# Two attention layers on eight cores: another order for the opening maxima, for V's second half and for the key differences

## The chip, the cores and the metric

The kernel runs on the 8 cores of one Trainium2 chip. Each core computes one image of the batch of 8 and the cores exchange nothing. A time is the device time of the slowest core, in microseconds (us). Names of engines: PE is TensorE's matmul stream and PEld its weight loads, DVE is VectorE, ACT is ScalarE, POOL is GpSimd, and SP is the engine that issues the DMAs.

## What is computed

x has 8 images of 512 channels with 32x32 = 1024 positions. Two layers follow each other. Each is attention with 8 heads of 64 channels:

```
layer 0: qkv = w_qkv x;  a = softmax(q^T k / 8) over keys;  o = w_proj (v a^T)
         x1 = groupnorm(o; 8 groups) * gamma + beta + x
layer 1: h = groupnorm(x1; 8 groups) * norm_w + norm_b;  qkv = qkv_w h + qkv_b
         y = x1 + proj_w (attention as above) + proj_b
```

All of it is in float32. The kernel reaches this accuracy with f16 matmuls: an operand is split in a high f16 part and a low f16 part (the rounding rest), and each product is three matmuls, high by high, high by low and low by high.

## The kernel before, in words

**Units of work.** The 8 heads are handled as 4 pairs; the two heads of a pair (h = 0 and 1) lie on the two halves of the 128 partitions, so their matmuls use 64 rows of PE each. Within a head the 1024 queries are handled in two halves of 512. A layer is 68 steps: step S computes the scores of one tile of 128 keys by 512 queries for head 0, and for head 1 the tile of four steps before (`LAG = 4`), so steps 0 to 3 and 64 to 67 have one head only. A pair takes 16 steps.

**A step on PE** (`attend` in `block.tensor`, `scores` at L723): the scores of step S into one of two PSUM bank pairs (`s_bank`); one group of maxima (L641); what `PRE[S]` lists; two key tiles of sums (`add_sum`, L752 to L756, from step 7 on); in each fourth step from step 2 a transpose of the row maxima (L648); a second group of maxima if there is one; what `POST[S]` lists. ACT takes the exponential of the scores twice, into `p_f32` (L1009) and, rounded, into `p_hi` (L1012), and between the two it empties a bank that a product of the next pair has filled ("late" evictions). POOL forms `p_lo`. DVE reads the maxima (L1155 for two banks, L1157 for one), forms the low parts of the next pair, moves the shifts and divides.

**Maxima and shifts.** Before a head's scores for a half of the queries can be used, the maximum over all keys is needed for each query. For it PE multiplies the high parts alone (64 rows, 512 columns, into `m_bank`, two banks) and DVE reduces each bank over the columns. After eight such tiles DVE joins the maxima, PE transposes them, DVE scales them into `shift_rows` and a DMA of 1 KB that SP issues (`place_shift`, L438) puts them as one row into `q_shift`. They enter the scores as a fourth pass, of a matmul with `k_shift`, in the first two key tiles of a half; that pass waits for the DMA in the first.

**Products of the next pair.** `("qk", p, b)` is 12 matmuls of 512 columns: b = 0 and 1 are the halves of the queries, 2 and 3 those of the keys. Half of the 12 are issued in `POST[S]` and half in `PRE[S + 1]`, and the bank (`g_bank`) is emptied late in step S + 1. `QK_STEPS` sets S. Keys are written by ACT twice (`k_f32`, L990, and `k_hi`, L991), and then DVE makes `k_lo`, `k_gap`, `k_step` in `split_keys` (L1108): four operations for the first half of the keys, three for the second. Differences of keys that lie 256 columns apart replace all key tiles but the first two, so that a score in PSUM is carried on from the step before the last.

**The opening of a layer** computes q, k and v of pair 0. The order of PE is in `open_layer`: Q0 and K0 over the four channel tiles, then in layer 0 K1 (12 matmuls), four single maxima alternating with the four parts of Q1 (3 matmuls each), four more maxima alternating with the four quarters of V's first half (12 matmuls of 128 columns each, L789). Layer 1 has V's first half ahead of K1 and the maxima between the parts of K1 and Q1. Then, in both layers, 24 of the 48 matmuls of V's second half, `("v", L, 0, 1)`, the transpose of the first maxima, an early group of two maxima, the other 24 matmuls, and a second early group. ACT and DVE empty that half at the end of their own `open_layer`. The key differences of the opening are POOL's in both kernels (L540 to L551). In layer 0 DVE also makes the low parts of pair 1's weights in it, after groups 5, 6, 8 and 9 (`OPEN_WEIGHT_MAXIMA`). SP's queue holds, in order, the shift of (0, 0), in layer 0 two loads of 768 KB for layer 1 (`load_next`, L453), of which the second waits for the last of these low parts, and then all further shifts.

## Time and profile before

| | |
|---|---|
| three timed runs | 512.16, 513.04, 513.07 us; median 513.04 |
| profiled execution, its own time | 511.95 us |
| its span on the slowest core, core 2 | 510.4 us |
| spans of the eight cores | 508.6 to 510.4 us, mean granted clock 0.970 to 0.977 |
| busy of the span | PE 92%, PEld 52%, DVE 64%, ACT 68%, POOL 63% |
| chain that ended last | PE 67%, DVE 12%, issue 8%, ACT 8%, POOL 4% |

Busy shares are of the span. The granted clock is the share of TensorE's full speed: 1.00 is 2.4 GHz and 0.50 is 1.2 GHz. "Idle before" is the time an engine stood still ahead of a row, with what ended it. Matmuls overlap, so the time of one (380 ns for 512 columns) is longer than the distance to the next (216 ns).

### The profile page before, as it was taken

To read this page: it belongs to the slowest core of one execution; us is meant where nothing else is said; L and a number is where in the kernel's file an instruction comes from. 1 tells how busy PE (TensorE), PEld (TensorE's weight loads), DVE (VectorE), ACT (ScalarE), POOL (GpSimd) and SP (SyncE) were. 2 spreads that over 40 slices of the span, in tenths; PEclk is the share of its full clock that TensorE was granted. 3 is DMA by queue.
4 is the path that set the end of the run, shared out by engine and by line. 5 is a ranking of instruction groups with operands and counts; after the bars stand their busy time and mean duration, and the time that the engine had idled before them with its cause. 6 is when DMAs were issued, how large, how long until landed. Compare 5 with 4: busy or idle time off the path is not lost.

```text
span 510.4 us, 14965 instructions; the slowest of 8 cores (508.6 to 510.4 us)
## 1 busy us (share of the span) xinstructions
PE 469.6 (92%) x5721; PEld 265.5 (52%) x5721; DVE 325.4 (64%) x520; ACT 346.9 (68%) x458; POOL 320.9 (63%) x292
## 2 busy tenths in 40 slices
PE   7976889989999899899989868999999999999997
PEld 4431247545764466555464312476457554665554
DVE  3773576687877776855588644766676668664034
ACT  5643477867787878994547333779877868889730
POOL 2442368766877778994014533587768777989910
PEclk9986899999999999999999878999999999999999
DMA  7740000000011001000000100000000010000004
GB/s 216 238 127 0 0 1 3 3 3 1 8 59 41 6 5 60 3 3 3 1 1 2 43 0 0 3 2 3 1 2 4 3 42 1 3 3 1 3 22 145
DMA packets 8277, 13.59 MB, mean 27 GB/s; under 512 B 912, under 2 KB 5264, under 8 KB 8208
## 3 DMA queue, kind: packets, MB, share of 16 engines
q1 hardware_dynamic: 8208, 12.63, 8.2%
q8 instruction: 48, 0.79, 0.6%
q14 instruction: 21, 0.17, 0.1%
HBM read 10.50 MB, written 2.10 MB: 25 GB/s over the span
## 4 chain that ended last, share of the span: by engine, by line
PE 67%; DVE 12%; issue 8%; ACT 8%; POOL 4%; DVEq 0%; ACTq 0%; POOLq 0%
PE g_bank L628 18%; PE s_bank L723 13%; PE m_bank L641 7%; PE o_bank L752 5%; DVE maxes L1155 5%; PE s_bank L662 4%; PE o_bank L756 4%; PE o_bank L754 3%; POOL p_lo L527 3%; PE s_bank L766 2%; PE m_bank L662 2%; ACT p_hi L1012 2%; DVE w_lo L1094 2%; DVE k_step L1108 2%; ACT k_hi L991 1%
## 5 line engine op out<-in xcount | busy, mean ns | idle before, releaser
L527 POOL TENSOR_TENSOR p_lo<-p_f,p_hi 128x512 f16<-128x512 f32 x252 | 296.2, 1208 | 112.7 <-ACT p_hi L1012 112.2
L1155 DVE TENSOR_REDUCE maxes<-m_bank 128x2 f32<-128x1024 f32 x116 | 141.8, 1223 | 72.8 <-PE m_bank L641 72.8
L1009 ACT ACTIVATE p_f<-s_bank 128x1024 f32<-128x1024 f32 (+1 forms) x136 | 134.0, 985 | 77.1 <-PE s_bank L723 75.3
L1012 ACT ACTIVATE p_hi<-s_bank 128x1024 f16<-128x1024 f32 (+1 forms) x136 | 133.9, 985 | 0.0
L752 PEld LDWEIGHTS o_bank<-v,p_hi 128*128 128x128 f16 x960 | 86.9, 97 | 43.9 <-issue 41.5
L752 PE MATMUL o_bank<-v,p_hi 128*128 128x65 f16 x960 | 100.1, 195 | 6.5 <-POOL p_lo L527 4.9
L754 PE MATMUL o_bank<-v,p_hi 128*128 128x64 f16 x960 | 99.5, 193 | 0.0
L756 PE MATMUL o_bank<-v,p_lo 128*128 128x65 f16 x960 | 99.0, 193 | 0.0
L641 PE MATMUL m_bank<-k_hi,q_hi 64*128 64x512 f16 x256 | 68.4, 391 | 25.5 <-DVE maxes L1155 24.7
L754 PEld LDWEIGHTS o_bank<-v,p_hi 128*128 128x128 f16 x960 | 87.9, 99 | 2.4
L756 PEld LDWEIGHTS o_bank<-v,p_lo 128*128 128x128 f16 x960 | 88.0, 97 | 0.0
L723 PE MATMUL s_bank<-q_hi,k_lo 64*128 64x512 f16 x256 | 53.1, 382 | 0.0
L723 PE MATMUL s_bank<-q_hi,k_step 64*128 64x512 f16 x192 | 53.0, 392 | 0.0
L723 PE MATMUL s_bank<-q_lo,k_step 64*128 64x512 f16 x192 | 51.5, 382 | 0.0
L641 PEld LDWEIGHTS m_bank<-k_hi,q_hi 64*128 64x128 f16 x256 | 18.6, 95 | 60.2 <-issue 48.7
L628 PE MATMUL g_bank<-w_hi,x_hi 128*128 128x128 f16 x224 | 39.1, 220 | 0.5 <-DVE o_lo L1141 0.5
L628 PE MATMUL g_bank<-x_hi,w_hi 128*128 128x512 f16 x96 | 39.1, 407 | 0.0
L628 PE MATMUL g_bank<-w_hi,x_lo 128*128 128x128 f16 x224 | 39.0, 219 | 0.0
L628 PE MATMUL g_bank<-w_lo,x_hi 128*128 128x128 f16 x224 | 39.0, 219 | 0.0
L628 PE MATMUL g_bank<-x_hi,w_lo 128*128 128x512 f16 x96 | 38.9, 405 | 0.0
L628 PE MATMUL g_bank<-x_lo,w_hi 128*128 128x512 f16 x96 | 38.9, 405 | 0.0
L628 PEld LDWEIGHTS g_bank<-w_hi,x_hi 128*128 128x128 f16 x224 | 22.1, 99 | 6.7 <-issue 6.7
(261 smaller groups left out, 812.3 us busy)
## 6 DMA issues: line engine op xcount, KB each, us to landing
w_in<-w_qkv SPq DMA_DIRECT2D x5, 768.0 KB, 4.6
x_f<-x SPq DMA_DIRECT2D x8, 256.0 KB, 7.2
proj_in<-w_proj SPq DMA_DIRECT2D x4, 512.0 KB, 4.1
out<-y SPq DMA_DIRECT2D x7, 256.0 KB, 2.5
y<-w_qkv SPq DMA_DIRECT2D x2, 768.0 KB, 11.6
w_in<-w_qkv SPq DMA_DIRECT2D x4, 192.0 KB, 5.3
q_shift<-shift_rows SPq DMA_DIRECT2D x32, 1.0 KB
out<-y SPq DMA_DIRECT2D x2, 128.0 KB, 2.0
```

The lines of the kernel that those rows point to most:

```text
L527: pool.tensor_tensor(p_lo[:, place(S, h), :], p_f32[:, S % RING, half_cols(h)], p_hi[:, place(S, h), :], ALU.subtract).then_inc(p_rest, 1)
L628: last = pe.matmul(areas[k // run], *terms[k], start=(k % run == 0), stop=(k % run == run - 1))
L641: last = pe.matmul(m_of[b], q_hi[own(h), p % 2, nt * P:(nt + 1) * P], k_hi[own(h), p % 2, half_cols(mh)], start=True, stop=True)
L662: last = pe.matmul(o, *terms[k], start=(k == 0), stop=(k == len(terms) - 1))
L723: last = pe.matmul(s_of[S % 2][h], those[k][0], those[k][1], start=those[k][2], stop=(k == len(those) - 1), skip_group_check=True)
L752: pe.matmul(o[:, c:c + HALF + 1], hi, v[:, st, mt, h, 0:HALF + 1], start=first, stop=False, skip_group_check=True)
L754: pe.matmul(o[:, c:c + HALF], hi, v[:, st, mt, h, VL:VL + HALF], start=False, stop=False, skip_group_check=True)
L756: ins = pe.matmul(o[:, c:c + HALF + 1], lo, v[:, st, mt, h, 0:HALF + 1], start=False, stop=last, skip_group_check=True)
L766: last = pe.matmul(open_bank[L][it], *term, start=(k == 0 and n == 0), stop=(k == CT - 1 and n == len(terms) - 1))
L1009: act.activation(whole, source, ACT.Exp, scale=EXP_SCALE)
L1012: act.activation(high, source, ACT.Exp, scale=EXP_SCALE).then_inc(p_made, 1)
L1155: dve.tensor_reduce(maxes[:, to:other + 1:other - to], m_bank[:, :, :], AX.X, ALU.max).then_inc(max_read, 1)
```

## The change

The opening maxima now stand right between the products of K1 and Q1 in both layers. In layer 0, V's first half comes after the eighth maximum, in two halves around the transpose and the first early group. V's second half leaves the opening in both layers: 16 of its matmuls are issued at the end of each of the steps 0, 1 and 2, and it is emptied in step 3. To make room, pair 1's q and k products move two steps later (steps 4, 6, 8, 10 instead of 2, 4, 6, 8), and so do some maxima that need them; the other pairs keep their steps. Two of the four low weight parts of layer 0's opening move to steps 0 and 1. In all pairs DVE makes the key differences in the step after the one in which ACT has emptied the bank, behind that step's reading of maxima. (`split_keys` runs on DVE alone in both kernels.)

```
-QK_STEPS = {2: 2, 0: 4, 3: 6, 1: 8}
+QK_STEPS = ({2: 2, 0: 4, 3: 6, 1: 8}, {2: 4, 0: 6, 3: 8, 1: 10})
-OPEN_WEIGHT_MAXIMA = {5: 0, 6: 1, 8: 2, 9: 3}
+OPEN_WEIGHT_MAXIMA = {8: 0, 9: 1}
+FIRST_WEIGHT_STEPS = {0: 2, 1: 3}
...
-    for S in range(6, 8 * 7 + 2):
-        group = []
+    for S in range(6, 8):
+        step_groups[S].append(((0, (1, 1, 2 * S - 8)), (1, (1, 1, 2 * S - 7))))
+    for S in range(8, 10):
+        step_groups[S].append(((0, (0, 2, 2 * S - 16)), (1, (0, 2, 2 * S - 15))))
+    for S in range(10, 8 * 7 + 2):
+        group = [(1, (1, 2 + (S - 10) // MT, (S - 10) % MT))]
         if S < 8 * 7 - 2:
-            group.append((0, (0, 2 + (S - 6) // MT, (S - 6) % MT)))
-        group.append((1, (1, 1, S - 2)) if S < 10 else (1, (1, 2 + (S - 10) // MT, (S - 10) % MT)))
+            group.insert(0, (0, (0, 2 + (S - 6) // MT, (S - 6) % MT)))
...
+    for S, part in ((0, 0), (1, 1), (2, 2)):
+        POST[S].append((("v", 0, 1), 16 * part, 16 * part + 16))
+    EVICT[3].append(("v", 0, 1))
...
-        for b, S in QK_STEPS.items():
+        for b, S in QK_STEPS[p == 0].items():
+    KEYS_LEFT = {S: [it for it in EVICT_LATE.get(S - 1, []) if it[0] == "qk" and it[2] >= 2] for S in range(STEPS)}
...  open_layer of block.tensor
-                if L == 0:
-                    for k in range(CT):
-                        pe.wait_ge(*x_split(L, k, 1))
-                        open_products(L, K1, k)
-                    for n in range(CT):
-                        first_maximum(n)
-                        open_products(L, Q1, n)
-                    for n in range(QT):
-                        first_maximum(QT + n)
-                        first_values(n)
-                else:
+                if L:
                     for j in range(QT):
                         first_values(j)
                     pe.wait_ge(x1_made, len(X1_ORDER))
...
+                for k in range(CT):
+                    pe.wait_ge(*x_split(L, k, 1))
+                    open_products(L, K1, k)
+                    if k:
+                        first_maximum(k - 1)
+                open_products(L, Q1, 0)
+                first_maximum(CT - 1)
+                for k in range(1, CT):
+                    open_products(L, Q1, k)
+                    if k == 1:
+                        first_maximum(QT)
+                    first_maximum(QT + k)
+                if L == 0:
+                    for j in range(QT // 2):
+                        first_values(j)
                 pe.wait_ge(const_ready, 1)
                 turn_shift(L, (0, 0))
                 maxima(L, EARLY_GROUPS[0])
-                products(("v", L, 0, 1), size // 2, size)
+                if L == 0:
+                    for j in range(QT // 2, QT):
+                        first_values(j)
                 maxima(L, EARLY_GROUPS[1])
...  attend of block.vector
-                    for it in EVICT[S] + EVICT_LATE[S]:
-                        evict(of_layer(L, it))
+                    for it in KEYS_LEFT[S] + EVICT[S] + EVICT_LATE[S]:
+                        if it in KEYS_LEFT[S] or not keys_of(of_layer(L, it)):
+                            evict(of_layer(L, it))
...
+                    if L == 0 and S in FIRST_WEIGHT_STEPS:
+                        weights_low((QKV, 0, 1), FIRST_WEIGHT_STEPS[S])
```

## Rows read from the trace of the kernel before

**Rows 1.** The page's slices: granted clock in tenths, 40 slices of the span.

```profile
PEclk9986899999999999999999878999999999999999
```

**Rows 2.** Windows, exponential 0 to 12 of each layer: busy us (count), clock, DMA.

```profile
30.68:78.57 47.89, 37.79 (x271) 14.78 (x271) 28.17 (x37) 24.83 (x34) 21.59 (x18) 0.82 0.12 32
288.27:334.40 46.13, 35.94 (x271) 14.42 (x271) 27.88 (x38) 24.84 (x35) 21.76 (x18) 0.85 0.02 5
```

**Rows 3.** Windows inside these: one in each layer's first steps.

```profile
33.50:36.50 3.00, 2.05 (x7) 0.47 (x7) 1.39 (x2) 1.29 (x3) 1.56 (x2) 0.72 0.83 237
...
290.00:294.00 4.00, 2.22 (x8) 0.55 (x7) 2.22 (x3) 2.17 (x4) 1.87 (x3) 0.60 0.01 2
```

**Rows 4.** Timeline of PE, layer 0: maxima that waited (start, us, row, idle before).

```profile
31.37 0.37 PE L641 MATMUL m_bank<-k_hi,q_hi 64*128 64x512 f16 x1 [0.79 <-DVE maxes L1155]
...
35.64 1.01 PE L641 MATMUL m_bank<-k_hi,q_hi 64*128 64x512 f16 x2 [0.88 <-DVE maxes L1155]
...
49.91 1.01 PE L641 MATMUL m_bank<-k_hi,q_hi 64*128 64x512 f16 x2 [3.93 <-DVE maxes L1155]
```

**Rows 5.** Timeline of DVE, layer 0's opening and steps 3 to 5.

```profile
29.01 1.09 DVE L1094 SCALAR_TENSOR_TENSOR w_lo<-w_in,w_hi 128x384 f16<-128x384 f32 x1
...
46.05 0.43 DVE L1108 TENSOR_TENSOR k_lo<-k_f,k_hi 128x256 f16<-128x256 f32 x1 [2.86 <-ACT k_hi L991]
...
46.73 1.38 DVE L1108 TENSOR_TENSOR k_step<-k_f 128x256 f16<-128x256 f32 x1
...
48.55 1.22 DVE L1155 TENSOR_REDUCE maxes<-m_bank 128x2 f32<-128x1024 f32 x1
```

**Rows 6.** Timeline of PE, layer 0's opening and step 0.

```profile
16.94 0.39 PE L641 MATMUL m_bank<-k_hi,q_hi 64*128 64x512 f16 x1
...
24.52 0.39 PE L641 MATMUL m_bank<-k_hi,q_hi 64*128 64x512 f16 x1
...
29.22 0.59 PE L641 MATMUL m_bank<-k_hi,q_hi 64*128 64x512 f16 x2
29.57 0.37 PE L723 MATMUL s_bank<-q_hi,k_hi 64*128 64x512 f16 x1
...
30.21 0.38 PE L723 MATMUL s_bank<-q_shift,k_shift 64*128 64x512 f16 x1
```

**Rows 7.** Timeline of ACT: K0 in layer 0's opening, and the first exponential.

```profile
15.71 0.68 ACT L974 ACTIVATE k_hi<-g_bank,no_bias 128x512 f16<-128x512 f32 x1
...
30.68 0.60 ACT L1009 ACTIVATE p_f<-s_bank 128x512 f32<-128x512 f32 x1 [0.87 <-PE s_bank L723]
```

**Rows 8.** Timeline of PE, layer 1's opening: transpose and the two early groups.

```profile
284.52 0.28 PE L648 MATMUL o_bank<-rows_ident 128*128 128x128 f32 x1
284.73 0.60 PE L641 MATMUL m_bank<-k_hi,q_hi 64*128 64x512 f16 x2
...
286.81 0.59 PE L641 MATMUL m_bank<-k_hi,q_hi 64*128 64x512 f16 x2
```

**Rows 9.** Timeline of SP's queue, layer 0: first shift, and the two loads.

```profile
28.03 0.72 SPq L438 DMA_DIRECT2D q_shift<-shift_rows  x1
28.86 3.27 SPq L453 DMA_DIRECT2D w_in<-w_qkv  x2
```

**Rows 10.** The chain that ended last, steps 13 to 15: start, us, what.

```profile
86.10 1.34 PE g_bank L628 x24
87.44 0.75 PE s_bank L723 x6
...
90.58 0.97 PE s_bank L723 x7
```

**Rows 11.** Timeline of PE, later pairs: maxima that waited.

```profile
107.45 0.39 PE L641 MATMUL m_bank<-k_hi,q_hi 64*128 64x512 f16 x2 [1.68 <-DVE maxes L1155]
...
121.31 0.39 PE L641 MATMUL m_bank<-k_hi,q_hi 64*128 64x512 f16 x2 [0.73 <-DVE maxes L1155]
...
157.40 0.39 PE L641 MATMUL m_bank<-k_hi,q_hi 64*128 64x512 f16 x2 [0.26 <-DVE maxes L1155]
...
362.72 0.39 PE L641 MATMUL m_bank<-k_hi,q_hi 64*128 64x512 f16 x2 [1.11 <-DVE maxes L1155]
```

More of the change, by code:

```diff
@@ L110, in build_program @@
             if p < PAIRS - 1:
-                items += [("qk", L, p + 1, b) for b in sorted(QK_STEPS, key=QK_STEPS.get)]
+                items += [("qk", L, p + 1, b) for b in QK_STEPS[0]]
             else:
@@ L812, in open_layer @@
                     pe.wait_ge(x1_made, len(X1_ORDER))
-                    for k in range(CT):
-                        pe.wait_ge(*x_split(L, k, 1))
-                        open_products(L, K1, k)
-                        if k:
-                            first_maximum(k - 1)
-                    open_products(L, Q1, 0)
-                    first_maximum(CT - 1)
-                    for k in range(1, CT):
-                        first_maximum(QT + k - 1)
-                        open_products(L, Q1, k)
-                    first_maximum(2 * QT - 1)
-                pe.wait_ge(open_act, L * ACTS + OPEN_ACT[L]["whole", K0] + 1)
-                size = len(terms)
-                products(("v", L, 0, 1), 0, size // 2)
+                for k in range(CT):
[13 more added lines that the diff above has]
+                        first_values(j)
                 pe.wait_ge(const_ready, 1)
@@ L847, in side @@
                             continue
+                        if it == ("v", 0, 1) and k0 == 0:
+                            pe.wait_ge(open_act, L * ACTS + OPEN_ACT[L]["whole", K0] + 1)
                         if it == ("v", 1, 0) and k0 == 0 and L == 0:
@@ L975, in open_layer @@
                     ins.then_inc(open_act, 1)
-                evict(("v", L, 0, 1))
             def evict(item):
@@ L1194, in open_layer @@
                         read_shift(L, (0, 0))
-                evict(("v", L, 0, 1))
             def attend(L):
```

## The prediction

> **What bounds the kernel now.** I read the page's slices first. PE is the busiest engine, and its granted clock is at full speed everywhere except in two places, the third to fifth slice and the 23rd to 25th [rows 1]: the first steps of each layer. So I cut the same stretch out of both layers, from the first exponential to that of step 12 [rows 2]. In layer 0 it is 47.89 us long, PE is busy for 37.79, and the mean clock is 0.82. A mean of 0.82 between 1.00 and 0.50 means that 0.36 of the stretch, 17.2 us, ran at 1.2 GHz, which cost up to half of it, 8.6 us. The stretch is then 29.2 us of work at 2.4 GHz, 8.6 us of slow clock and 10.1 us of idle PE. Layer 1 by the same working: 46.13 = 29.0 + 6.9 + 10.2. So 18.7 and 17.1 us are lost, and a gain has to come from there.
>
> Next the timeline of PE. In steps 1 to 3 each group of maxima waits for DVE's reading of the group before, about 0.8 to 1.1 us a step [rows 4], and behind these waits the clock falls (0.72 and 0.60 in the windows of [rows 3]). The longest wait is 3.93 us in step 4: the second group of maxima needs DVE's reading of the first, and DVE had been waiting 2.86 us for ACT's k_hi, then did the four key operations, and only then read (48.55) [rows 4, 5]. That wait brought the second fall of the clock. Layer 1 shows the same two.
>
> **The change part by part.**
>
> *Opening, layer 0.* Before, the first maximum is at 16.94, the last at 24.52, and the scores begin at 29.57 [rows 6]. V's second half takes 48 products out of it: 24 take 1.34 us [rows 10], so 2.7 us. Against it, the first maximum would now come after K1's second part, 1.4 us earlier than before, but K0's high part is only there at 16.39 (15.71 and 0.68) [rows 7]; PE stands for about 0.9 us, where before K1's other two parts were the cover. From there: two parts of K1, four of Q1 (0.75 each with the change of shape) and eight maxima (0.32 each) end at 23.3; then DVE reads, PE does 24 products, transposes, does the early group, 24 products, and the second early group at 27.05, held up by DVE's reading of the first. Scores begin at 27.3, so 2.3 us earlier. Bounds: 2.7 less 0.9 is 1.8, and 2.7 if the 0.9 is hidden in the DVE chain.
>
> *Opening, layer 1.* The 48 products there had filled two gaps: between the last maximum and the transpose, and between the two early groups (284.73 and 286.81, with DVE's reading of 1.23 between) [rows 8]. Without them PE stands instead, 2.8 us in all, and the scores begin at most 0.3 us earlier. I take 0.3; bounds 0 and 0.5.
>
> *V in steps 0 to 2.* 16 products are 0.9 us with the change of shape 1.0, three times: 3.0 us into the stretch. They go where PE waits 0.8 to 1.1 us a step, so these waits go. What is late next? In step 0 of layer 0 the second early group is read behind a low weight part (such a part took 1.09 us [rows 5]; two of them remain ahead of or beside it): about 1.05 us wait. In layer 1 0.55, in its steps 1 and 2 nothing. ACT empties V in step 3, where it is idle.
>
> *Steps 3 to 8.* Pair 1's products are 48 of 512 columns in both kernels, only two steps later, so their work cancels up to step 12. New waits by the order of the step: the shift of head 1 is read behind the maxima of step 2 and its DMA is needed by the fourth pass of step 4. A shift's DMA takes at most 2.2 us (issued 28.03, used without a wait at 30.21) [rows 6, 9]. Before, half clock and 12 products gave it time; now PE arrives about 0.85 us early. In layer 0 more: the second load now waits for a low part made in step 1, about 34.4 us, and SP issues the shift behind it. The two loads take 4 us or so from issue (DMA still at 0.83 of its share at 33.5 to 36.5 [rows 3]), and a 1 KB transfer behind it in the queue waits: 1.5 us. In step 4 the two groups of maxima now have nothing between them: one reading of 1.22 us plus 0.2 of handover [rows 5], 1.45 us. Step 5: 0.15. Step 6: 0.75 and 0.7. In step 6 the key differences (0.43 + 0.42 + 1.38 + 0.43 [rows 5]) stand ahead of a shift that step 8 needs: 1.15 us in layer 0, 1.3 in layer 1. Layer 0 waits: 1.05 + 1.5 + 1.45 + 0.15 + 0.75 + 1.15 = 6.05. Layer 1: 0.55 + 0.85 + 1.45 + 0.15 + 0.7 + 1.3 = 5.0. I add 1.0 us to each for small ones that I don't see (bounds 0 and 3). What goes is the 3.93 us wait: the differences are made a step later, behind the reading, and DVE waits no more for ACT.
>
> The Trainium skill (DMA: Bandwidth & Descriptors, Queues, rings and completion order) says that each DMA engine takes the descriptors of a ring in order. By that a shift behind the second load lands after it. The row on SP's queue shows both kinds issued by the same engine; no row of before has them overlapping. Without such an order the 1.5 us would be 0.85, and the sum 0.65 us better.
>
> *The clock.* Before, four falls took 17.2 + 13.8 = 31 us at 1.2 GHz [rows 2], 7.75 each, or up to 3.9 us of time. In layer 0 after, steps 0 to 3 are filled, but the waits of step 4 (1.5 and 1.45 us) look like those that preceded a fall [rows 3, 4]. In layer 1 the 2.8 us of new idle in the opening do. I take one fall in each layer, at 3.5 us (part of a slow stretch hides waits).
>
> Sum for the stretch: layer 0, 29.2 + 3.0 + 6.05 + 1.0 + 3.5 = 42.75, against 47.89: 5.15 gained, with the opening 7.45. Layer 1, 29.0 + 3.0 + 5.0 + 1.0 + 3.5 = 41.5 against 46.13: 4.65, with the opening 4.95.
>
> *Key differences in pairs 2 and 3.* DVE waits there 0.4 to 1.7 us for k_hi before the differences, and two steps on PE's maxima wait. There are eight such waits, four in a layer: 1.68, 0.73, 0.26, 0.73 in layer 0 and 1.11, 0.73, 0.25, 0.73 in layer 1 (the 0.73 stands for three alike, the 0.26 for two) [rows 11], 6.2 us in all. With the reading ahead of the differences DVE needs no wait and has a step of slack. Bounds 0 (ACT or POOL late instead) and 6.2; I take 4.3, nearer to the rows. Steps otherwise are PE's: 0.75 to 0.97 for scores and 1.34 for half a product [rows 10], and DVE's load does not grow.
>
> Total 7.45 + 4.95 + 4.3 = 16.7 us. The profiled execution took 511.95 us (span 510.4), so 495.25; the median of the shown runs is 1.09 higher: **496.3 us**.
>
> **The rivals.**
>
> *A. The clock does not fall.* V fills steps 0 to 2, and the waits of step 4 are parted by scores. For it: before, falls came only after several waits in a row. Against: nearly 3 us of idle close together, in both layers. 2 x 3.5 us more: 489.3.
>
> *B. The clock falls twice in each layer, as before.* For it: in layer 0 steps 4 and 6 to 8 each have waits, in layer 1 the opening and step 4. Against: before, the second fall came with 3.9 us of idle in one piece, and no wait left is that long. 7 us worse: 503.3. The Trainium skill (TensorE: Matmul & The Clock Gate, A second HAM failure mode) says that short idle stands between groups of matmuls can make the clock swing between its levels. The trace agrees in steps 1 to 3, where waits of 0.8 to 1.1 us were enough [rows 3, 4]. By that rule this rival's time holds.
>
> *C. The later differences bring nothing*, as ACT's exponentials or POOL's low parts are late next. DVE is idle enough; ACT's k_hi comes between its two exponentials in any case. 4.3 us worse: 500.6.
>
> *D. Slower.* From step 4 on the waits for shifts and readings keep TensorE at 1.2 GHz until step 12. Place: steps 4 to 11, some 21 us of work in each layer that take 42, while they hide 4 us of waits: 17 us a layer instead of the 3.5. Total 27 us worse than forecast: 523. It decides once 17 us of each layer beyond my 7 run at the lower level (half of it is time, 8.4 us a layer, the gain of 16.7). Against it: before, the mean fall was 7.75 us.
>
> That the change does not do what it says: the differences are with VectorE in both kernels, so this part of its name changes nothing and is at nothing in the sum.
>
> **How the numbers follow.** Forecast 0.42, A 0.22, B 0.18, C 0.12, D 0.03, anything else 0.03. The forecast's own bounds: openings 1 us, small waits 2 us a layer, later pairs 1.9 better or 4.3 worse. The range runs from A with its better bounds, 487, to B and a little beyond, 504.5. A difference under 0.2% (1 us) cannot be told from none; faster 0.93, same 0.02, slower 0.05.
>
> **What would show it.** In the timeline of PE of after: scores of layer 0 beginning near 27.3; no 3.9 us wait in step 4, but a fourth pass that comes late and 1.45 us between two groups of maxima; 16 products of 128 columns at the end of steps 0 to 2. The stretch from exponential 0 to 12 should be near 42.8 and 41.5 us, with a mean clock near 0.92. The eight waits of [rows 11] should be gone, or shorter. Wrong: stretches above 46 us (B or D), under 39 (A), or the waits of later pairs replaced by others.

## The result, and the profile after

The changed kernel takes 524.73 us (median of 4 runs, 524.06 to 524.95) beside 512.90 for the kernel before. The ratio is 1.0231, 95% interval 1.0214 to 1.0249: 2.3% slower, where 496.3 us and 3% faster were forecast, and outside the range of 487 to 504.5. The profiled execution took 524.67 us, its slowest core (7) has a span of 523.1 us, and the other cores 517.5 to 522.3. Some executions run longer, whatever the kernel, in a state of the chip in which the granted clock of one or both halves of its cores is lower; all times (medians) and ratios here leave them out.

First the same stretches as in [rows 2], then the rest of each layer's 67 exponentials, from the first exponential of step 12 to the last. These are windows of the kernel after; the columns are start and end, length, and busy us (count) of PE, its weight loads, DVE, ACT and POOL, then granted clock, DMA share, GB/s.

```profile
30.60:79.90 49.30, 39.14 (x318) 17.60 (x316) 33.16 (x38) 25.81 (x35) 26.49 (x22) 0.90 0.08 23
295.30:346.10 50.80, 42.05 (x318) 19.02 (x318) 31.55 (x38) 25.81 (x35) 24.41 (x20) 0.84 0.02 5
79.90:245.10 165.20, 155.24 (x2230) 92.97 (x2230) 123.44 (x169) 129.25 (x162) 127.15 (x106) 0.98 0.05 15
346.10:502.50 156.40, 151.32 (x2231) 91.57 (x2231) 97.31 (x135) 123.39 (x143) 124.07 (x106) 1.00 0.02 6
...
295.00:300.00 5.00, 4.41 (x25) 2.20 (x24) 2.12 (x4) 1.09 (x2) 1.15 (x1) 0.50 0.16 64
```

And the same two late stretches of the kernel before:

```profile
78.57:238.20 159.63, 151.82 (x2232) 91.76 (x2232) 116.82 (x169) 128.89 (x163) 127.80 (x109) 1.00 0.05 15
334.40:489.70 155.30, 151.19 (x2231) 91.61 (x2231) 90.95 (x134) 122.99 (x143) 125.09 (x109) 1.00 0.02 6
```

The first stretches were 47.89 and 46.13 us [rows 2] and are 49.30 and 50.80; the late ones grew by 5.57 and 1.10. The sum, 12.75 us, is the whole difference of the spans (523.1 less 510.4). Forecast were 42.75 and 41.5 for the first two and 4.3 less in the late ones. One column stands out: DVE's busy time. In the late stretches it grew by 6.6 us in layer 0 and by 6.4 in layer 1, with the same count of instructions in layer 0 and one more in layer 1. The instructions did not become more, they became longer.

DVE's key differences are where. The line's own view in the kernel before (minimum/median/maximum ns, then the shapes):

```profile
L1108 DVE TENSOR_TENSOR k_gap<-k_f x12: 418/556/693, 46.4 to 421.7; 128x256 f32<-128x256 f32 x6, 128x512 f32<-128x512 f32 x6
L1108 DVE TENSOR_TENSOR k_step<-k_f x12: 419/684/1378, 46.7 to 422.3; 128x256 f16<-128x256 f32 x6, 128x512 f16<-128x512 f32 x6
L1108 DVE TENSOR_TENSOR k_lo<-k_gap,k_step x12: 425/1327/1461, 48.2 to 423.1; 128x256 f16<-128x256 f32 x6, 128x512 f16<-128x512 f32 x6
```

and in the kernel after:

```profile
L1109 DVE TENSOR_TENSOR k_gap<-k_f x12: 1020/1373/1644, 55.5 to 435.7; 128x256 f32<-128x256 f32 x6, 128x512 f32<-128x512 f32 x6
L1109 DVE TENSOR_TENSOR k_step<-k_f x12: 412/1506/1643, 56.8 to 436.6; 128x256 f16<-128x256 f32 x6, 128x512 f16<-128x512 f32 x6
L1109 DVE TENSOR_TENSOR k_lo<-k_gap,k_step x12: 426/1418/1460, 58.3 to 438.4; 128x256 f16<-128x256 f32 x6, 128x512 f16<-128x512 f32 x6
```

The same operation (`k_gap` or `k_step`) with the same shape runs short or long, 0.42 or 1.38 us on 256 columns, 0.69 or 1.64 on 512, nearly 1 us apart, with a few between; `k_lo` of 512 columns takes 0.69 or 1.46. All 42 key operations together took 32.2 us before and 52.1 after. In the kernel before 12 of the 42 ran long, and the first of each group never; in the kernel after 38 did. Every long one, in both kernels, has a low part of POOL beside it. DVE's timeline of the kernel before shows the second group of layer 0 (the bracket is the idle time ahead and what ended it):

```profile
65.97 0.69 DVE L1108 TENSOR_TENSOR k_gap<-k_f 128x512 f32<-128x512 f32 x1 [1.65 <-ACT k_hi L991]
66.58 0.69 DVE L1108 TENSOR_TENSOR k_step<-k_f 128x512 f16<-128x512 f32 x1
67.37 1.46 DVE L1108 TENSOR_TENSOR k_lo<-k_gap,k_step 128x512 f16<-128x512 f32 x1
```

It starts as soon as ACT has made k_hi, ahead of ACT's p_hi, for which POOL waits. The timeline of DVE, kernel after, steps 6 and 10 of layer 0, shows what stands behind them:

```profile
54.51 1.05 DVE L1109 TENSOR_TENSOR k_lo<-k_f,k_hi 128x256 f16<-128x256 f32 x1
55.49 1.38 DVE L1109 TENSOR_TENSOR k_gap<-k_f 128x256 f32<-128x256 f32 x1
56.78 1.37 DVE L1109 TENSOR_TENSOR k_step<-k_f 128x256 f16<-128x256 f32 x1
58.26 0.43 DVE L1109 TENSOR_TENSOR k_lo<-k_gap,k_step 128x256 f16<-128x256 f32 x1
58.60 0.27 DVE L1169 TENSOR_SCALAR shift_rows<-o_bank 4x128 f16<-4x128 f32 x1
...
70.51 1.64 DVE L1109 TENSOR_TENSOR k_gap<-k_f 128x512 f32<-128x512 f32 x1
72.08 1.64 DVE L1109 TENSOR_TENSOR k_step<-k_f 128x512 f16<-128x512 f32 x1
73.83 1.45 DVE L1109 TENSOR_TENSOR k_lo<-k_gap,k_step 128x512 f16<-128x512 f32 x1
75.20 0.27 DVE L1169 TENSOR_SCALAR shift_rows<-o_bank 4x128 f16<-4x128 f32 x1
75.40 0.16 DVE L1181 RECIPROCAL recip<-o_bank 128x4 f32<-128x4 f32 x1
75.67 0.42 DVE L1183 TENSOR_TENSOR o_pair<-o_bank,recip 128x256 f32<-128x256 f32 x1
```

The timeline of POOL, kernel after, over the same two places:

```profile
53.01 4.86 POOL L535 TENSOR_TENSOR p_lo<-p_f,p_hi 128x512 f16<-128x512 f32 x4 [7.13 <-ACT p_hi L1013]
...
69.02 5.71 POOL L535 TENSOR_TENSOR p_lo<-p_f,p_hi 128x512 f16<-128x512 f32 x4 [3.33 <-ACT p_hi L1013]
```

POOL was busy from 53.01 to 57.87, and the three key operations of DVE in that time are the long ones; the fourth, at 58.26, took 0.43. From 69.02 to 74.73 it was busy again, and all three are long. Then the timeline of PE, kernel after (start, us, row, idle before it and what ended that):

```profile
41.01 0.37 PE L731 MATMUL s_bank<-q_shift,k_shift 64*128 64x512 f16 x1 [2.44 <-DMA q_shift<-shift_rows]
43.20 1.01 PE L649 MATMUL m_bank<-k_hi,q_hi 64*128 64x512 f16 x2 [1.48 <-DVE maxes L1156]
59.34 0.19 PE L760 MATMUL o_bank<-v,p_hi 128*128 128x65 f16 x1 [1.93 <-DVE shift_rows L1169]
76.45 0.22 PE L760 MATMUL o_bank<-v,p_hi 128*128 128x65 f16 x1 [3.32 <-POOL p_lo L535]
111.86 0.39 PE L649 MATMUL m_bank<-k_hi,q_hi 64*128 64x512 f16 x2 [1.56 <-DVE maxes L1156]
165.07 0.54 PE L636 MATMUL g_bank<-x_hi,w_hi 128*128 128x512 f16 x1 [1.70 <-DVE q_lo L1101]
291.44 0.30 PE L656 MATMUL o_bank<-rows_ident 128*128 128x128 f32 x1 [1.21 <-DVE rows_ident L1163]
293.75 0.59 PE L649 MATMUL m_bank<-k_hi,q_hi 64*128 64x512 f16 x2 [1.48 <-DVE maxes L1156]
```

The 3.93 us wait of [rows 4] is gone. In its place are 2.44 for a shift's DMA and 1.48 between the two groups. And the sums (L760, products of p with V) wait twice: 1.93 us in step 7 for DVE to have read a shift, where the kernel before had no wait, and 3.32 us in step 11, where it had 1.03. The row names POOL's low part as the releaser there, as one of them ended last, at 76.29. But the sum that waits is the first of head 1 (`add_sum`), and the low part that it reads is that of step 4, done long before. What it waits for is `o_read`, the division (75.67 + 0.42 = 76.09), which frees the bank of sums. Both stand behind the key differences in DVE's step. In layer 1 the same two waits are 2.06 and 3.32 us.

### The profile page after: what moved, and what is told of

Read it like the earlier page. It is cut to its first block, busy times and chain, and to the rows that moved or that the text cites. A ratio compares the mean times of both kernels' runs of the same rounds, so it can differ in the third digit from the quotient of the medians.

```text
span 523.1 us, 14965 instructions; the slowest of 8 cores (517.5 to 523.1 us)
## 1 busy us (share of the span) xinstructions
PE 475.9 (91%) x5721; PEld 268.8 (51%) x5721; DVE 346.6 (66%) x520; ACT 348.3 (67%) x458; POOL 325.2 (62%) x292
## 4 chain that ended last, share of the span: by engine, by line
PE 70%; DVE 13%; issue 8%; DMA 3%; POOL 2%; ACT 2%; SPq 1%; DVEq 0%; ACTq 0%; POOLq 0%
PE s_bank L731 17%; PE g_bank L636 16%; PE m_bank L649 8%; PE o_bank L760 6%; PE o_bank L764 4%; PE o_bank L762 4%; DVE maxes L1156 4%; PE s_bank L670 4%; DVE k_step L1109 2%; POOL p_lo L535 2%; DVE k_gap L1109 2%; PE m_bank L670 2%; PE s_bank L774 2%; DMA x_f<-x 2%; DMA q_shift<-shift_rows 1%
## 5 line engine op out<-in xcount | busy, mean ns | idle before, releaser
L535 POOL TENSOR_TENSOR p_lo<-p_f,p_hi 128x512 f16<-128x512 f32 x252 | 300.3, 1220 | 118.7 <-ACT p_hi L1013 117.3
L760 PE MATMUL o_bank<-v,p_hi 128*128 128x65 f16 x960 | 101.6, 196 | 15.8 <-POOL p_lo L535 9.8
L760 PEld LDWEIGHTS o_bank<-v,p_hi 128*128 128x128 f16 x960 | 87.8, 98 | 52.9 <-issue 50.8
L762 PE MATMUL o_bank<-v,p_hi 128*128 128x64 f16 x960 | 101.0, 194 | 0.0
L764 PE MATMUL o_bank<-v,p_lo 128*128 128x65 f16 x960 | 100.6, 194 | 0.0
L762 PEld LDWEIGHTS o_bank<-v,p_hi 128*128 128x128 f16 x960 | 88.8, 99 | 2.1
L649 PE MATMUL m_bank<-k_hi,q_hi 64*128 64x512 f16 x256 | 71.8, 393 | 16.5 <-DVE maxes L1156 14.4
L636 PE MATMUL g_bank<-w_hi,x_hi 128*128 128x128 f16 x224 | 40.9, 225 | 0.0
L636 PE MATMUL g_bank<-w_lo,x_hi 128*128 128x128 f16 x224 | 40.7, 224 | 0.0
L636 PE MATMUL g_bank<-w_hi,x_lo 128*128 128x128 f16 x224 | 40.6, 224 | 0.0
L731 PE MATMUL s_bank<-q_shift,k_shift 64*128 64x512 f16 x64 | 25.7, 402 | 3.6 <-DMA q_shift<-shift_rows 3.6
```

The source lines that it names most:

```text
L535: pool.tensor_tensor(p_lo[:, place(S, h), :], p_f32[:, S % RING, half_cols(h)], p_hi[:, place(S, h), :], ALU.subtract).then_inc(p_rest, 1)
L636: last = pe.matmul(areas[k // run], *terms[k], start=(k % run == 0), stop=(k % run == run - 1))
L649: last = pe.matmul(m_of[b], q_hi[own(h), p % 2, nt * P:(nt + 1) * P], k_hi[own(h), p % 2, half_cols(mh)], start=True, stop=True)
L731: last = pe.matmul(s_of[S % 2][h], those[k][0], those[k][1], start=those[k][2], stop=(k == len(those) - 1), skip_group_check=True)
L760: pe.matmul(o[:, c:c + HALF + 1], hi, v[:, st, mt, h, 0:HALF + 1], start=first, stop=False, skip_group_check=True)
L762: pe.matmul(o[:, c:c + HALF], hi, v[:, st, mt, h, VL:VL + HALF], start=False, stop=False, skip_group_check=True)
```

## The experiments

Two views of each: the time, and the lengths of the same four stretches (exponential 0 to 12 and 12 to 67 of layer 0, then of layer 1) in its profile. "Key work" is the sum of the 42 key operations of DVE. The ratio is to the kernel before, on the same chip, with its 95% interval. "POOL's waits" are introduced with the fifth run. The runs are from several chips, so small differences between two rows are better taken from the ratios.

| kernel | us | ratio | key work | layer 0 | layer 1 |
|---|---|---|---|---|---|
| before | 512.9 | 1 | 32.2 | 47.9 / 159.6 | 46.1 / 155.3 |
| after | 524.7 | 1.0231 (1.0214-1.0249) | 52.1 | 49.3 / 165.2 | 50.8 / 156.3 |
| after, differences in their old step | 519.3 | 1.0134 (1.0118-1.0150) | 32.8 | 50.4 / 159.6 | 52.6 / 155.3 |
| before, differences one step later | 514.5 | 1.0033 (1.0011-1.0054) | 48.2 | 45.7 / 165.0 | 44.4 / 156.3 |
| after, differences last in DVE's step | 518.5 | 1.0114 (1.0078-1.0150) | 50.0 | 43.7 / 166.9 | 44.8 / 161.7 |
| after, POOL's work cut away beside them | 494.7 | 0.9652 (0.9636-0.9668) | 22.4 | 41.1 / 155.5 | 42.8 / 151.8 |
| after, POOL's waits | 498.9 | 0.9725 (0.9700-0.9751) | 22.5 | 43.6 / 157.6 | 44.2 / 152.0 |
| after, load behind the shift | 521.6 | 1.0167 (1.0125-1.0208) | | 47.2 / 165.1 | 50.9 / 156.2 |
| before, differences out of PSUM | 517.8 | 1.0079 (1.0051-1.0107) | 24.4 | 48.1 / 160.2 | 49.2 / 157.3 |
| new opening, differences old step, out of PSUM | 518.3 | 1.0104 (1.0071-1.0138) | | 48.6 / 160.0 | 49.7 / 157.2 |
| before, one step later, POOL's waits | 498.6 | 0.9737 (0.9711-0.9764) | 22.5 | 42.2 / 157.6 | 45.6 / 152.0 |
| after, POOL's waits, load | 495.8 | 0.9674 (0.9659-0.9689) | 22.5 | 40.6 / 157.7 | 44.0 / 152.1 |
| the same, fillers for PE | 489.2 | 0.9541 (0.9524-0.9558) | 22.5 | 39.3 / 157.6 | 38.9 / 152.0 |
| before, POOL's waits | 505.5 | 0.9848 (0.9818-0.9879) | 22.5 | 46.9 / 156.3 | 46.4 / 152.6 |
| after, fillers | 518.3 | 1.0099 (1.0068-1.0130) | 52.0 | 51.9 / 165.0 | 43.9 / 156.3 |

### Which half of the change costs

The kernel after, with the key differences back in the step of their product:

```
-  for it in KEYS_LEFT[S] + EVICT[S] + EVICT_LATE[S]:
-      if it in KEYS_LEFT[S] or not keys_of(of_layer(L, it)):
-          evict(of_layer(L, it))
+  for it in EVICT[S] + EVICT_LATE[S]:
+      evict(of_layer(L, it))
```

> The changed kernel with the key differences back in the step in which ACT empties their bank (before the reading of later maxima), everything else of the change kept. Theory K (the deferral of the key differences costs the time: it puts them beside POOL's low parts, where both share a way to SBUF, and ahead of a shift and a division that PE's sums wait for): 506 us (503 to 510), k_gap and k_step back at 0.42 us for 256 and 0.69 us for 512 columns, PE's waits of 1.9 us in step 7 and 3.3 us in step 11 gone. Theory O (the new opening and the products two steps later cost the time, by the shift's DMA and a clock that falls): 520 us or more, with k_gap just as short.

Measured 519.32 us, 6.7 above before. The late stretches are those of before to the tenth (159.6 and 155.3), so all that the kernel after lost there comes from the later differences. The first stretches are longer still than in the kernel after, by 1.1 and 1.8 us: with the new opening and V in steps 0 to 2, the old place of the differences is dearer. Theory K (503 to 510 us) missed, and the time is nearly theory O's: of the 12 us that the change costs, only 5.4 go with the deferral, and 6.7 stay while key work is as short as before (32.8 us). They are in the first stretches: step 0 to 1 of layer 1, for one, takes 5.3 us here and 5.2 in the kernel after, but 1.9 in the kernel before. The 3.9 us wait is back in it, now at 55 us, in the timeline of PE of this kernel:

```profile
55.05 1.01 PE L649 MATMUL m_bank<-k_hi,q_hi 64*128 64x512 f16 x2 [3.88 <-DVE maxes L1156]
```

The other half alone, on the kernel before (`KEYS_LEFT` of step S holds the second key products of the list of S - 1):

```
+  KEYS_LEFT = {S: [it for it in EVICT_LATE.get(S - 1, []) if it[0] == "qk" and it[2] >= 2] for S in range(STEPS)}
-  for it in EVICT[S] + EVICT_LATE[S]:
-      evict(of_layer(L, it))
+  for it in KEYS_LEFT[S] + EVICT[S] + EVICT_LATE[S]:
+      if it in KEYS_LEFT[S] or not keys_of(of_layer(L, it)):
+          evict(of_layer(L, it))
```

> The kernel before with the deferral of the key differences alone. Theory K: 520 us (516 to 526), k_gap and k_step of 256 columns near 1.4 us and DVE some 15 to 20 us busier. Theory O: 510 us or below, since the eight waits of maxima in later pairs (6.2 us) and the one of 3.9 us in step 4 go.

Measured 514.52, 1.9 above before on the same chip. The longer operations came as theory K said, the time did not (it had at least 516). It gains 2.2 and 1.8 us in the first stretches (the long wait goes) and loses 5.4 and 1.0 in the late ones. Key work is 48.2 us, 16 more. The two halves alone cost 6.7 and 1.9, together 11.8: they do not add up. That each takes away slack that the other used would explain it, but no run shows which slack.

### Is it their place in DVE's step?

The kernel after, with the later differences behind the shift and the division instead of ahead of them:

```
-  for it in KEYS_LEFT[S] + EVICT[S] + EVICT_LATE[S]:
+  for it in EVICT[S] + EVICT_LATE[S]:
   ... (shift, division)
+  for it in KEYS_LEFT[S]:
+      evict(of_layer(L, it))
```

> The changed kernel with the deferred key differences as the last of VectorE's work in their step, behind the shift, the second group of maxima, the division and the low weight parts. If what costs is that they stand ahead of the shift and the division (blocking): 514 us, and the waits of the sums in steps 7 and 11 gone. If it is their length beside POOL (contention): 521 to 524 us, with k_gap still near 1.4 us and PE waiting for maxima instead.

Measured 518.45, 6.3 below after and between the two expected times. The waits of the sums in steps 7 and 11 are gone, and the first stretches fall to 43.7 and 44.8. But key work is still 50.0 us, and the maxima now wait for it, on PE in this kernel:

```profile
58.52 0.59 PE L649 MATMUL m_bank<-k_hi,q_hi 64*128 64x512 f16 x2 [0.97 <-DVE maxes L1156]
...
74.04 0.54 PE L649 MATMUL m_bank<-k_hi,q_hi 64*128 64x512 f16 x2 [1.72 <-DVE maxes L1156]
```

The late stretches are the longest of all. So the place decides who waits for the long operations, not whether someone does.

### Is it POOL beside them?

The kernel after, with POOL's low parts of p cut to 2 of 512 columns in the tiles around the key differences (this kernel leaves that part of the sum out; one memset of `p_lo` on POOL comes first):

```
+  size = 2 if any(KEYS_LEFT.get(T) for T in (S, S + 1, S + 2)) else COLS
-  pool.tensor_tensor(p_lo[:, place(S, h), :], ...)
+  pool.tensor_tensor(p_lo[:, place(S, h), 0:size], ...)
```

> The changed kernel with POOL's low parts cut to 2 of 512 columns in the tiles of the step of each deferred group of key differences and of the two steps before it, so that POOL is nearly idle beside them (these columns of the low parts are left out of the computation; the rest of that tile is zero or old). One memset of 16 times 512 columns is added on POOL in the first microseconds. Contention: k_gap and k_step fall to 0.42 and 0.69 us, VectorE is 15 to 19 us less busy, time 515 us (510 to 519). Blocking by order alone: the durations fall too if they share a way, but the time stays at 521 or more. If VectorE's operations keep 1.4 us, POOL is not what stretches them.

Measured 494.73, far below the 515 expected, and key work 22.4 us. The line's view of the key gap:

```profile
L1113 DVE TENSOR_TENSOR k_gap<-k_f x12: 416/549/685, 52.8 to 406.9; 128x256 f32<-128x256 f32 x6, 128x512 f32<-128x512 f32 x6
```

The maximum is 685 ns, where it was 1644. This run also takes work from POOL (325 us busy to 253), so its time is only a bound. The next keeps all of the work: POOL waits, ahead of the low parts of the tile that would stand beside a group of key differences, until that group is done.

```
+  for _, p, b in KEYS_LEFT.get(S + 1, []):
+      pool.wait_ge(k_split, (L * (PAIRS - 1) + p - 1) * SPLITS + (SPLITS if b == 3 else 4))
```

> The changed kernel, with POOL made to wait, before the low parts of the tile of the step ahead, until VectorE's deferred key differences are done; nothing is left out. If the order in which the two engines take a shared way decides (theory P), the key operations fall to about 0.42 and 0.69 us and VectorE is 15 us less busy, while POOL starts up to 4 us later in twelve places: 517 us (512 to 521). If they are stretched by something else, their durations stay and the time rises above 525.

Measured 498.88 us, 25.8 below the kernel after, for a wait on an engine that has time. The range expected began at 512: the durations were foreseen, and what they are worth in time was again far off. DVE's timeline in steps 6 and 10, the answer to the rows above:

```profile
54.23 0.41 DVE L1111 TENSOR_TENSOR k_lo<-k_f,k_hi 128x256 f16<-128x256 f32 x1
54.56 0.42 DVE L1111 TENSOR_TENSOR k_gap<-k_f 128x256 f32<-128x256 f32 x1
54.90 0.42 DVE L1111 TENSOR_TENSOR k_step<-k_f 128x256 f16<-128x256 f32 x1
...
67.83 0.68 DVE L1111 TENSOR_TENSOR k_gap<-k_f 128x512 f32<-128x512 f32 x1
```

and PE's, where 2.88 us for the shift's DMA remain and the wait of step 11 is 0.32, now with its true releaser:

```profile
41.01 0.37 PE L733 MATMUL s_bank<-q_shift,k_shift 64*128 64x512 f16 x1 [2.88 <-DMA q_shift<-shift_rows]
...
71.09 0.19 PE L762 MATMUL o_bank<-v,p_hi 128*128 128x65 f16 x1 [0.32 <-DVE o_pair L1185]
```

POOL does the low parts afterwards in one piece of 8.95 us, with 10.11 us of idle ahead of it, and PE waits for POOL nowhere between steps 4 and 12.

A rule that fits it is in the Trainium skill (SBUF — State Buffer, Who interferes with whom): a DVE instruction with two inputs in SBUF takes its second through a read interface that it shares with GpSimd, and contends with a GpSimd instruction that reads SBUF; a DVE instruction with at most one SBUF input, outside its 2-port modes, does not. The trace agrees for key differences and p_lo, which have two SBUF inputs each. DVE's maxima and its query low parts read PSUM, and their 1.22 and 0.75 us stay the same beside POOL. DVE's low weight parts (`w_lo`, 384 columns) have two SBUF inputs and do not stay the same: 0.54 to 1.51 us, in the kernel before as well as after. POOL's low parts are stretched too where they meet: one of the kernel after, at 73.13, took 1.60 us, against a mean of 1.19 in this run.

### Can DVE read the keys from PSUM instead?

The kernel before, with one of the two inputs (the later keys) read from the product's bank in PSUM, so that each operation has at most one SBUF input, and the bank freed only when the differences are done. `from_bank` is a SCALAR_TENSOR_TENSOR, since it adds the bias as well:

```
-  subtract(k_step[:, st, late], k_f32[:, late], k_f32[:, early_cols])
+  from_bank(k_step[:, st, late], g_late, k_f32[:, early_cols])
   (the gap likewise, in place in the bank)
-  return (g_high, INDEX[item] + 1) if keys_of(item) else ...
+  return k_split, ...          (for keys: what the next product waits for)
```

> The kernel before, with the key differences formed from the keys in PSUM instead of from two SBUF tensors: k_lo, k_step and the gap (written back in place) read the bank, so that each operation has at most one SBUF input; the bank is handed on when VectorE is done. Theory P: no key operation is longer than 0.45 us for 256 and 0.76 us for 512 columns whatever POOL does, VectorE's key work falls from 32 to about 24 us, and the time falls by 2 to 5 us: 509 us. Without P: durations as before, 512 to 514 us.

Measured 517.82. The durations came as theory P says: none above 0.752 us, though 26 of the 42 have POOL beside them, and key work 24.4 us. The other form of operation is not the reason: `k_lo` from the bank is still a TENSOR_TENSOR and has at most 0.693 us, and `w_lo`, a SCALAR_TENSOR_TENSOR out of SBUF, is still stretched here, to 1.51. But the time, expected to fall to 509, rose by 0.8%: the bank is held longer and the next product waits for it. PE's timeline of this kernel:

```profile
68.02 0.38 PE L630 MATMUL g_bank<-x_hi,w_hi 128*128 128x512 f16 x1 [1.21 <-DVE k_lo L1110]
```

The same edit on the new opening, with the differences in their old step (the edit of the first experiment and this one together):

> The changed kernel with the key differences in their old step and formed from PSUM as in the run before. Theory P says 4 us below the kernel with only the keys put back (519.3), thus 515, and still above the kernel before, since the opening and the later products cost by themselves.

Measured 518.33, 1.0 below the same kernel with the differences out of SBUF (4 were expected). So reading from PSUM is a second, independent sign for the cause of the long operations, and no remedy.

### The deferral and POOL's waits, each alone

Now on the kernel before, the deferral with POOL's waits (the edits of the second and of the fifth run):

> The kernel before with the deferral of the key differences and POOL's waits for them, but with the old opening and the old steps. If POOL's order is what turned the deferral's gain (2.0 us slower than before when alone) around: 505 us (502 to 508). Compared with the run that has the new opening as well (498.9), it gives what the opening and the later steps bring once the keys cost nothing: 4 to 8 us. If the opening is worth nothing this one is at 499.

and POOL's waits alone, with the differences in their old step:

> The kernel before, with nothing but POOL's waits: before the low parts of the tile in whose step ACT has emptied a bank of keys, POOL waits until VectorE has its differences. The key work there was 32 us against 23 us unhindered. If the gain of the run with deferral and waits (498.6) comes from taking POOL out of the way alone, this one is at 499 to 502. If it needs the deferral (VectorE no more waits for ACT ahead of the differences, 19 us in all), this one is at 508 to 511.

Measured 498.58 and 505.54, the second between the two times expected. So the deferral by itself costs 1.9 us, and with POOL out of the way it gains 7.0 by the medians (505.54 to 498.58) or 5.7 by the ratios (0.9848 to 0.9737; the two ran on different chips). POOL's waits alone gain 7.4 on a chip where before took 512.97. The long key operations thus cost something in the kernel before too: 32.2 us against 22.5. The new opening with V in steps 0 to 2 adds nothing to either: 498.88 with it, 498.58 without.

The late stretches say more. With POOL's waits they are 156.3 and 152.6 us without the deferral, 157.6 and 152.0 with it. So the deferral gains nothing in pairs 2 and 3; its gain lies in the first stretches.

### The shift's DMA, and PE's clock

The second load of layer 0 is issued behind the shift of step 2:

```
-  load_next(1, (QKV, 0, 1))      (ahead of the shift)
+  if L == 0 and S == 2:          (behind it)
+      load_next(1, (QKV, 0, 1))
```

> The changed kernel with the second load of layer 1's weights issued behind the shift of step 2 in SP's queue. If the shift's DMA is slow because it lands behind that load, PE's wait of 2.4 us in layer 0's step 4 falls to 1 us and the time by 1.5 to 3 us (521.7 to 523.2), more if the clock then holds. If a shift's DMA takes this long by itself (layer 1 has no load beside it and its wait there was 0.3 us at half clock), the wait stays above 2 us and the time at 524.7.

Measured 521.6 us (521.16 and 522.04), and step 3 to 4 of layer 0 went from 4.1 to 2.2 us. The shift's DMA, issued at 36.89 in this run, now lands after 1.55 us instead of 3.43, and PE's wait for it is 0.56 instead of 2.44. The stretch of layer 0 is 2.1 us shorter than after's, that of layer 1, where there is no such load, the same. On top of POOL's waits:

> The changed kernel with POOL's waits for the deferred key differences and the second load of layer 1's weights behind the shift of step 2. The load alone brought about 3 us; here PE's wait for the shift's DMA in layer 0's step 4 (2.9 us) should fall below 0.7: 496.5 us (495 to 498). If that wait is only replaced by the next one, 498.5 or more.

Measured 495.81; layer 0's stretch falls by 3.0 us, to 40.6. What is left in layer 1 is the clock. The kernel with fillers adds products with no use to it (of 256 columns), 11 and 14 in layer 1's opening, where PE waits for DVE, and 13 in step 4 of both layers:

```
+  if L: keep_busy(s_of[0][1], 11)        (ahead of the transpose)
+  if L: keep_busy(s_of[0][1], 14)        (between the two early groups)
+  if S == LAG: keep_busy(s_of[1][1], 13)
```

> The run before this one with matmuls of no use put where PE stands: 11 and 14 of 256 columns in layer 1's opening, where V's second half had been, and 13 between the two groups of maxima of step 4 in both layers. They go into unused banks. If the idle PE in layer 1's opening is what lets the clock fall in its steps 0 to 2 (step 0 to 1 took 5.4 us against 1.8), that interval falls to 2.4 us and the time to 491 us (488 to 494). If the clock falls for another reason, or idle time has no part in it, 496 or more.

Measured 489.15 us, 4.6% faster than before and the best here. Its windows, exponential 0 to 12 of each layer:

```profile
30.65:69.90 39.25, 37.47 (x332) 18.36 (x330) 27.45 (x38) 25.76 (x36) 20.87 (x18) 0.96 0.08 25
277.57:316.42 38.85, 36.37 (x332) 17.83 (x332) 26.96 (x38) 25.76 (x35) 18.87 (x17) 1.00 0.02 7
```

and without the fillers, layer 1:

```profile
277.60:321.60 44.00, 40.37 (x320) 18.50 (x321) 26.74 (x38) 25.82 (x36) 18.91 (x17) 0.85 0.02 6
```

The clock in layer 1 is 1.00 instead of 0.85, and its first step takes 3.4 us instead of 5.2. The 13 fillers of layer 0 show no gain: its exponential 12 is at 69.90 with them and 69.71 without. On the kernel after alone, without POOL's waits and the other place of the load:

> The changed kernel with the fillers of layer 1's opening and of step 4 alone; POOL's order and the loads as changed. The fillers brought 6.7 us on top of the other two mends. If the clock's falls are a loss of their own, this one is 5 to 7 us under the changed kernel: 518.5 us. If the clock falls anyway at the waits of steps 7, 11 and 39, of 2 to 4 us each, no more than 3 us: 522 or above.

Measured 518.3, as expected: layer 1's first stretch falls from 50.8 to 43.9, layer 0's grows from 49.3 to 51.9. Of that growth 1.6 us is only its earlier start (29.00 instead of 30.60), and PE's wait for the shift's DMA was 3.35 us instead of 2.44. The long key operations (52.0 us) are still there with a clock of 1.00.

## Why the prediction was wrong, point by point

*What bounds it (opening paragraphs).* The reading of the waits and of the clock was right, and the 3.93 us wait went as said. What it left out was that DVE's operations had two durations in the very rows it quoted: 0.43 and 1.38 us for a two-input operation of 256 columns, one after the other [rows 5]. It added the 1.38 as a number, where it was a warning. The 3.93 was also not the last wait in line: two others of up to 3.32 us took its place.

*The price of the key differences: the step that failed.* The prediction took 0.43 + 0.42 + 1.38 + 0.43 = 2.66 us for them in their new place [rows 5]. They took 1.05 + 1.38 + 1.37 + 0.43 = 4.23 there; in step 10 they took 1.64 + 1.64 + 1.45 = 4.73, and 0.69 + 0.69 + 1.46 = 2.84 before. The price of before was that of a place: right behind k_hi, while ACT was still making p_hi and POOL had nothing to do. One step later they stand beside POOL's low parts. The sentence "DVE's load does not grow" was wrong by 19.9 us. With POOL's waits the same kernel takes 498.88, 2.6 us from the forecast of 496.3. That is near it in part by luck: POOL's waits take 7.4 us off the kernel before too, which the forecast did not count. Measured against the kernel before with the same waits (505.54), the change is worth 6.7 us by the medians and 6.3 by the ratios, where 16.7 were forecast. So this step gave the change its wrong sign, and others were too high by some 10 us together.

*Where the forecast's span was missed.* It was 493.7 us (510.4 less 16.7) against 523.1, so 29.4 too short: 11.0 in the late stretches (6.7 lost instead of 4.3 gained), 15.9 in the first ones (49.30 for 42.75, 50.80 for 41.5) and 2.6 in the openings. The 6.7 go with the key differences alone: they are not there with the differences in their old step. The early part is shared by the differences, the waits and the clock; no run parts it cleanly.

*Who waits for them: missed.* The prediction had the differences ahead of a shift, and priced the shift's DMA in step 8. It missed that the sums on PE wait for the reading of the shift, and for the division that frees their bank: 1.93 and 3.32 us in layer 0, 2.06 and 3.32 in layer 1. That is 10.6 us in all, 8.6 more than the 1.03 of each layer before, and none of it is in the sum. The DMA waits of step 8 that it did count, 1.15 and 1.3 us, are not in the rows.

*Opening, layer 0: 2.3 us forecast.* The scores begin at 28.50, not 27.3, and the first exponential is at 30.60 against 30.68 [rows 7]. On this core K0's high part was at 16.70, 1 us later than in [rows 7]. Over the profiles of this study the ten with the new opening start at 28.95 to 30.65, mean 29.7, the five with the old one at 30.6 to 31.03, mean 30.8: about 1.1 us. The difference to the forecast is in part the first shift, for which the fourth pass waited 0.83 us: its DMA took 3.38 (below).

*Layer 1: 0.3.* The last exponential of layer 0 to the first of layer 1 takes 50.11 before and 50.20 after: nothing.

*V in steps 0 to 2.* The products are where they were said to be, and the waits of steps 1 and 2 in [rows 4] are gone. That new opening and V together gain nothing in the end (498.88 against 498.58) was not foreseen, nor that with the old place of the differences they cost 6.7: in layer 1 the idle moved into the opening costs the clock, as the run with fillers there shows.

*Waits of steps 3 to 8.* The two groups of step 4: 1.45 forecast, 1.48 measured. Step 6: 0.75 and 0.83. The shift in step 4: 1.5 forecast in layer 0 and 0.85 in layer 1, 2.44 and 0.29 measured. Step 0: 1.05 in layer 0 and 0.55 in layer 1 forecast, none and 0.59 measured. The chain of waits of the kernel after has the DMA itself:

```profile
26.62 3.38 DMA q_shift<-shift_rows
37.45 3.43 DMA q_shift<-shift_rows
```

The second of these, at 37.45, was issued behind the second load (issued at 36.13); in the six other runs with that order it took 3.23 to 4.34. With the load behind it (36.89, the run with the load behind the shift), it took 1.55:

```profile
36.89 1.55 DMA q_shift<-shift_rows
```

The prediction took at most 2.2 us from one row of use without a wait [rows 6, 9], and that held for the second shift with the load behind it. That a load ahead makes it late was right, its price was not: the run with the load behind gained 3.1 us and the one on top of POOL's waits 3.1, where the prediction had 0.65 for it.

*The clock: one fall in each layer, 3.5 us.* Too small. Clocks of 0.90 and 0.84 in stretches of 49.3 and 50.8 us are 9.9 and 16.3 us at 1.2 GHz by the working of the prediction, so up to 4.9 and 8.1 us. In layer 1 the window from 295 to 300 us, right behind 1.21 and 1.48 us of idle in the opening and with 0.59 in it, has 0.50 as its mean. In the late stretch of layer 0 the clock fell again around 165 us, after the waits of 1.11 and 1.70; in the kernel before the whole late stretch is at 1.00.

*The eight waits of [rows 11]: 4.3 us gained.* They stayed: 1.56, 0.60, 1.11 and 0.61 in layer 0, 0.94, 0.60, 1.09 and 0.61 in layer 1, and the late stretches grew. In the run with POOL's waits all eight are gone and the late stretches are 5.3 us shorter than before's (2.06 and 3.24). But with POOL's waits on the kernel before, without the deferral, they are gone as well but for one of 0.35, and the late stretches are 6.0 shorter. So they were for the most part waits for long key operations, not for their order: near 4.3 us were to be had there, from another cause than the one named.

*The rivals.* A (no fall, 489.3) gives the time of another kernel only, the one with POOL's waits, the load's place and the fillers together: 489.15, with clocks of 0.96 and 1.00. B (two falls) is nearer to the clock seen, without its time. C, that the later differences bring nothing in pairs 2 and 3, had 0.12 and was nearer than the forecast: with POOL's waits they bring nothing there, without them they cost 6.7 us; its reason, ACT or POOL late next, was half right: POOL it was, but by its reads and not by its lateness. D said 523 us, 1.7 from the measured time, by a clock that stays low from step 4 to 12. The clock did not do that, the mean there is 0.90 and 0.84, so the number agrees by accident. The chance of 0.05 for slower was far too small: no rival carried an operation that grows by being moved.

## What to carry to other kernels

An operation's duration belongs to the place where it was measured: before a DVE operation with two SBUF inputs is moved, look at what POOL does at its new place, and if one group shows two durations for one shape, find out why before adding either. Where two engines contend, let the one with slack wait (here two lines: 7.4 us on the kernel before and 25.8 on the kernel after). And list, for every instruction that is put ahead of others on an engine, the semaphores that these others signal, down to the one that frees a bank.

## What of the hardware was not expected

- A subtraction of DVE with two SBUF inputs took 0.95 us more beside POOL's (0.42 to 1.38 us on 256 columns, 0.69 to 1.64 on 512), the same for both sizes of `k_gap` and `k_step`; `k_lo` of 512 columns took 0.77 more. POOL's 252 low parts have a mean of 1220 ns after and 1191 with its waits, 7 us in all, where DVE's 42 operations differ by 30 us.
- A 1 KB DMA from SBUF to SBUF took 3.2 to 4.3 us where a load of 768 KB was issued about 1 us ahead of it in the same queue (seven runs), and 1.55 us where that load came behind it (two runs). The first shift of the kernel after, with the loads behind it, took 3.38 all the same; why is open.
- 38 products in layer 1, put where PE stood idle, brought the clock of its first stretch from 0.85 to 1.00 and its length from 44.0 to 38.9 us; with 13 in layer 0, where no gain shows, the kernel lost 6.7 us (495.81 to 489.15).
